# Set products one low part earlier on GpSimd, and two of VectorE's subtractions moved to GpSimd

## What was changed

In GpSimd's order the set products move from ahead of `low1(0, t)` of tiles 2, 6 and 10 to ahead of `low1(2, t)` of tiles 1, 5 and 9, and the set's low part from behind the tile's first late gather to ahead of it. GpSimd takes the low part of the second part of the layer 1 weights (8 of 14 blocks) from VectorE, between early gathers 17 and 18, and `low1(0, 0)`. 21 gathers instead of 17 come ahead of the tiles, and the late ones and the writes of the rows are spread anew.

```diff
-EARLY_GATHERS = 17
-LATE_GATHERS = (1, 1, 2, 2, 2, 2, 2, 2, 1)
-WRITES_AT = {8: 1, 9: 3, 10: 4, 11: 5, 12: 6, 13: 7, 14: 8, 15: 9}
+FIRST_GATHERS = 17
+EARLY_GATHERS = 21
+LATE_GATHERS = (1, 1, 1, 2, 2, 2, 1, 1)
+WRITES_AT = {8: 1, 9: 2, 10: 3, 11: 4, 12: 5, 13: 6, 14: 7, 15: 8}
...
-            for n in range(EARLY_GATHERS):
+            def low_weights_second():
+
+                pool.wait_ge(w1_high, 2)
+                units = slice(ROUNDED_FIRST, HALVED)
+                nc.gpsimd.tensor_tensor(w1l[:, units, :], w1s[:, units, :], w1h[:, units, :].bitcast(F32),
+                                        ALU.subtract).then_inc(w1_low[1], 1)
+
+            for n in range(FIRST_GATHERS):
+                gather(n)
+            low_weights_second()
+            for n in range(FIRST_GATHERS, EARLY_GATHERS):
                 gather(n)
             for t in range(TILES):
                 late = EARLY_GATHERS + sum(LATE_GATHERS[:t])
                 late = range(late, late + sum(LATE_GATHERS[t:t + 1]))
+                low1(0, t)
                 if t in SET_AT:
-                    products_set(SET_AT.index(t))
-                if t:
-                    low1(0, t)
+                    low_set(SET_AT.index(t))
                 for n in late[0:1]:
                     gather(n)
-                if t in SET_AT:
-                    low_set(SET_AT.index(t))
                 if t < LAST:
                     low1(1, t)
                 for n in late[1:2]:
                     gather(n)
+                if t + 1 in SET_AT:
+                    products_set(SET_AT.index(t + 1))
                 if t < LAST:
                     low1(2, t)
...
@@ VectorE
-            low_weights(slice(0, ROUNDED_FIRST))
+            low_weights_first()
             low_stack()
             for h in range(2):
                 products_spread(1, h)
             products_alone(1)
-            low_weights(slice(ROUNDED_FIRST, HALVED))
             for t in range(TILES):
...
                 if t == 0:
-                    dve.wait_ge(w1_low, 2)
+                    dve.wait_ge(w1_low[0], 1)
+                    dve.wait_ge(w1_low[1], 1)
                     dve.wait_ge(l0_done, 2)
                     products1(1, t)
-                    low1(0, t)
                     low_short(t)
```

More of the change, by code:

```diff
@@ L175, in build @@
         w1_high = sem("w1_high")
-        w1_low = sem("w1_low")
+        w1_low = [sem(f"w1_low{i}") for i in range(2)]
         xin_in = [sem(f"xin_in{t}") for t in range(SPREAD)]
@@ L612, in _, with low_weights_first @@
         def _(dve):
-            def low_weights(units):
-                dve.wait_ge(w1_high, 1 if units.start == 0 else 2)
+            def low_weights_first():
+                dve.wait_ge(w1_high, 1)
+                units = slice(0, ROUNDED_FIRST)
                 nc.vector.tensor_tensor(w1l[:, units, :], w1s[:, units, :], w1h[:, units, :].bitcast(F32),
-                                        ALU.subtract).then_inc(w1_low, 1)
+                                        ALU.subtract).then_inc(w1_low[0], 1)
             def low_stack():
@@ L904, in _ @@
                 if t == 0:
-                    pe.wait_ge(w1_low, 1)
+                    pe.wait_ge(w1_low[0], 1)
                 layer1_high(0, t)
@@ L910, in _ @@
                 if t == 0:
-                    pe.wait_ge(w1_low, 2)
+                    pe.wait_ge(w1_low[1], 1)
                 layer1_high(1, t)
```

## The computation

```python
e = jnp.stack([tbl_f[ids[:, f]] for f in 32 fields], axis=1)     # (1024, 32, 64)
hidden = e; finals = []
for i, (w, b) in enumerate([(w0, b0), (w1, b1)]):                # w0 (128, 32*32), w1 (128, 64*32)
    z = jnp.einsum('bhd,bfd->bhfd', hidden, e).reshape(B, -1, 64)
    y = jax.nn.relu(jnp.einsum('bcd,oc->bod', z, w) + b[None, :, None])
    if i == 0: hidden, direct = y[:, :64], y[:, 64:]
    else: direct = y
    finals.append(direct)
h = jnp.concatenate([jnp.concatenate(finals, axis=1).sum(-1), dense_ctx], axis=1)   # (1024, 208)
h = jnp.maximum(h @ W_top1 + b_top1, 0.0)
h = jnp.maximum(h @ W_top2 + b_top2, 0.0)
y = h @ W_top3
```

## Baseline

| | |
|---|---|
| time, median of 3 (range) | 290.71 us (290.61 to 291.71) |
| the profiled execution's time | 290.0 us |
| its span, slowest core (all cores) | 288.0 us (281.8 to 288.0) |
| TensorE busy | 264.9 us (92%) |
| VectorE busy | 239.3 us (83%) |
| GpSimd busy | 230.4 us (80%) |
| ScalarE busy | 209.9 us (73%) |

### Its profile

One profiled execution on the slowest core, in us unless ns is written; L12 is line 12 of the kernel. 1 busy time (PEld: TensorE's weight loads), 2 busy tenths in 40 slices (PEclk: granted clock), 3 DMA queues, 4 the chain that ended last, 5 costly groups with the idle time before them and its releaser, 6 DMA issues.

```text
span 288.0 us, 2947 instructions; the slowest of 8 cores (281.8 to 288.0 us)
## 1 busy us (share of the span) xinstructions
PE 264.9 (92%) x942; PEld 174.8 (61%) x942; DVE 239.3 (83%) x160; ACT 209.9 (73%) x229; POOL 230.4 (80%) x89
## 2 busy tenths in 40 slices
PE   0858797999999999999999999999999999997985
PEld 0322355485767667676658585857576767765764
DVE  0252999997999999996899998988998989895971
ACT  3041798795969696975969696959696978878433
POOL 5775008989999999999999999798979696969600
PEclk9997599999999999999999999999999999999999
DMA  6698797582178655650298483701877491000000
GB/s 141 108 270 237 228 254 189 135 262 92 32 249 274 214 183 181 184 200 0 56 356 255 138 286 94 275 27 27 308 205 208 119 270 36 0 2 0 0 0 0
DMA packets 20176, 43.91 MB, mean 152 GB/s; under 512 B 11553, under 2 KB 12210, under 8 KB 16322
## 3 DMA queue, kind: packets, MB, share of 16 engines
q1 hardware_dynamic: 17922, 40.99, 45.9%
q10 hardware_dynamic: 1216, 1.69, 2.8%
q0 software_dynamic: 1024, 1.05, 2.6%
HBM read 40.31 MB, written 2.10 MB: 147 GB/s over the span
## 4 chain that ended last, share of the span: by engine, by line
POOL 31%; issue 29%; DVE 16%; PE 11%; ACT 9%; DMA 2%; DVEq 0%; ACTq 0%; POOLq 0%
POOL zl L314 24%; DVE z L700 7%; POOL rows L305 4%; PE y L799 4%; ACT topA L493 4%; DVE zcl L694 3%; DVE topA L688 3%; ACT zh L510 3%; DMA z<-in_w 2%; PE y L873 2%; DVE zp L677 2%; ACT y L503 1%; POOL zq L332 1%; PE topA L778 1%; POOL zql L342 1%
## 5 line engine op out<-in xcount | busy, mean ns | idle before, releaser
L314 POOL TENSOR_TENSOR zl<-z,zh 128x2048 fp32r<-128x2048 f32 (+1 forms) x45 | 189.5, 4231 | 31.3 <-ACT zh L510 31.0
L700 DVE TENSOR_TENSOR z<-topA,xrot 128x2048 f32<-128x2048 f32 (+1 forms) x48 | 100.9, 2102 | 0.3 <-PE y L808 0.3
L510 ACT ACTIVATE zh<-z 128x2048 fp32r<-128x2048 f32 (+1 forms) x48 | 84.9, 1768 | 6.7 <-DVE z L700 6.4
L861 PE MATMUL y<-zh,w1h 128*128 128x512 f32 x176 | 69.6, 395 | 2.4 <-ACT zh L510 2.3
L861 PE MATMUL y<-zh,w1l 128*128 128x512 f32 x176 | 68.7, 390 | 0.0
L493 ACT ACTIVATE topA<-y,cols 32x512 f32<-32x512 f32 (+1 forms) x96 | 62.2, 648 | 3.2 <-PE y L817 0.7
L799 PE MATMUL y<-z,w 128*128 128x512 f32 x128 | 61.7, 626 | 2.8 <-ACT xrot L526 1.9
L867 PE MATMUL y<-zl,w1h 128*128 128x512 f32 x176 | 54.1, 426 | 0.5 <-POOL zl L314 0.5
L799 PEld LDWEIGHTS y<-z,w 128*128 128x128 f32 x128 | 25.4, 201 | 29.7 <-issue 26.2
L867 PEld LDWEIGHTS y<-zl,w1h 128*128 128x128 f32 x176 | 32.8, 188 | 14.2 <-issue 7.0
L516 ACT ACTIVATE zch<-topA 128x1536 fp32r<-128x1536 f32 x16 | 23.2, 1448 | 25.1 <-DVE topA L688 25.1
(11 more groups left out here) (63 smaller groups left out, 186.5 us busy)
## 6 DMA issues: line engine op xcount, KB each, us to landing
xrot<-x_rows SPq DMA_DIRECT2D x30, 1024.0 KB, 7.3
xoth<-x_rows SPq DMA_DIRECT2D x14, 256.0 KB, 5.2
x_rows<-rows SPq DMA_DIRECT2D x31, 64.0 KB, 5.7
z<-in_w ACTq DMA_DIRECT2D x1, 768.0 KB, 6.7
zps<-zqh SPq DMA_DIRECT2D x12, 64.0 KB, 2.0
rows<-in_table,table_rows POOLq DMA_INDIRECT x32, 4.2
z<-in_w SPq DMA_DIRECT2D x1, 512.0 KB
xlow<-x_rows SPq DMA_DIRECT2D x8, 64.0 KB, 4.8
```

What stands on the lines that cost most here:

```text
L314: nc.gpsimd.tensor_tensor(zl[:, i, 0:SPLITS[i], :], z[:, i, 0:SPLITS[i], :], zh[:, i, 0:SPLITS[i], :].bitcast(F32), ALU.subtract).then_inc ...
L510: nc.scalar.activation(zh[:, i, 0:SPLITS[i], :], z[:, i, 0:SPLITS[i], :], ACT.Copy).then_inc(z_high[i], 1)
L700: nc.vector.tensor_tensor(z[:, i, 0:SPLITS[i], :], hidden, x, ALU.mult).then_inc(z_made[i], 1)
L861: mm = nc.tensor.matmul(y1[:, t % 2, :], w[:, FIRST_HALVED[i] + j, :], zh[:, i, j, :], start=False, stop=False)
```

## Expected

A loop of VectorE and ScalarE was taken to bound the kernel past tile 1, GpSimd close behind. Terms: -4.86 us (tiles) + 0.3 (backlog) + 0.3 (start) = -4.3 us, giving 286.4 us, range 285.3 to 288.2.

## Timing with the edit

Change in run time: -1.4%.

| | before | after |
|---|---|---|
| time, median (range) | 290.66 us (290.14 to 291.71), 4 runs | 286.65 us (285.79 to 287.31), 4 runs |
| ratio, 95% interval | | 0.9856 (0.9817 to 0.9894) |
| the profiled execution's time, its span | 290.0 us, 288.0 us | 287.31 us, 285.5 us |
| 12 tiles on VectorE, profiled core (from tile 3's layer 0 products to tile 15's) | 183.78 us | 181.58 us |
| TensorE, VectorE, GpSimd, ScalarE busy | 264.9, 239.3, 230.4, 209.9 us | 266.0, 236.3, 235.4, 209.2 us |

The kernel became 4.0 us faster, and 286.4 us with a range of 285.3 to 288.2 us had been forecast. The total was right; its parts were not.

What follows compares the result with a forecast made beforehand.

Steps and rivals of the forecast that it cites:

- The main cause: Tiles 2, 6 and 10: ScalarE stands still 10.9 us in three waits for GpSimd's set products; made earlier, they are ready.
- 4.86 us less 0.3 us: The 12 tiles: 4.86 us lost on tiles 2, 6 and 10 come back, except 0 to 1 us, entered as 0.3.
- 14.91 us a tile: Past tile 1: the loop of VectorE and ScalarE takes 14.91 us between layer 0 products; GpSimd needs 12.61 us.
- GpSimd's backlog: Around tiles 2, 6 and 10: set work and gathers exceed 14.91 us, leaving at most about 2.9 us behind tile 5.
- room of 3 to 4 us: GpSimd's low parts may run 3 to 4 us late before VectorE rewrites their buffer or TensorE comes to them.
- The start: Ahead of the tiles: GpSimd takes two subtractions in 16.9 us of idle time, its low parts begin later; +0.3 us.
- VectorE's saved microsecond: Tile 0: VectorE drops two subtractions and gains over a microsecond, which doesn't get through to the time.
- The late single products: GpSimd's products on which tile 2's layer 0 waits: they move by some 0.35 us behind the later first low parts.

Runs made afterwards that it cites:

- the second comparison at full clock: The changed kernel timed once more with no edit, beside the kernel before: 285.76 us against 289.56 us in the median, ratio 0.9849.

## Looking back

### Why the total was right and two of its terms were wrong

**The main cause was named rightly, but it is only 2.4 us of the 4.0 us.** The kernel became 4.0 us faster (290.66 to 286.65 us), and the one part of that whose cause is shown is this: ScalarE no longer waits for GpSimd's set products. The prediction said that ScalarE stood still at tiles 2, 6 and 10 for GpSimd's set products, and that making them one low part earlier would end that. It did: 10.9 us of such waits in the kernel before, none after, and 11.0 us again with the set products alone put back. That kernel's 12 tiles took 183.7 us where the changed kernel's take 181.5, and from tile 15's layer 0 products to the end it took 43.9 us, the changed kernel 43.6 us: 2.1 + 0.3 = 2.4 us. The prediction had no term for that last 0.3 us.

**The gain was put at 4.86 us less 0.3 us, and 2.2 us came.** The 12 tiles, from VectorE's layer 0 products of tile 3 to those of tile 15, took 183.78 us, which is 4.86 us over 12 times 14.91 us, and all of that had been written down to the set. The changed kernel took 181.58 us. Two pieces were not the set's to give.
- TensorE's own work, 1.06 us at tile 2. The prediction took 14.91 us a tile as the limit and named VectorE and ScalarE as its owners. TensorE needs 14.93 us itself: in the changed kernel the chain of work that ended last lies on it alone from 142.8 us to 237 us, and it leads that chain with 47%. At tile 2 it also has a single f32 matmul of 1.05 us, which is one fp32r matmul of 0.24 us from tile 4 on. With that matmul left out tile 2 took 14.7 us instead of 15.97 us. Tiles 2 and 3 together take 31.12 us with the set products early or late. The Trainium skill, "FP8 and Floating Point Precision", section "TensorE Precision Notes", has true FP32 as four passes through the array; 1.05 against 0.24 us agrees.
- GpSimd's backlog, 1.15 us over 14.91 us at tile 7. With the set's work and two gathers, GpSimd needs more than a tile's time there and falls behind. The prediction counted that nearly right, about 2.9 us behind tile 5 (2.6 us measured), but gave it room of 3 to 4 us and so a loss near 0.3 us. The room was 1.9 us: TensorE was through with its high parts at 142.0 us and wanted the second low part then, which would have been done at 140.1 us without the backlog. TensorE waited 0.82 us; with two gathers moved away tile 7 took 14.93 us again instead of 16.06 us.

These two, 0.24 us at tile 3 and some 0.02 us on each of nine others give the 2.66 us still lost, to a few hundredths; 4.86 - 2.66 = 2.2 us.

**The start was put at +0.3 us, and 1.6 us of gain are left over (4.0 us less 2.4 us), which the prediction had nowhere.** As far as it went the argument on the start held. VectorE's saved microsecond did not get through: from its first plain products to the layer 0 products of tile 3 it takes 26.35 us on seven of eight cores before, and 26.0 to 26.7 us on seven of eight after. The late single products follow the same chain, as GpSimd's first low part of 4.6 us does begin late (43.84 instead of 42.76 us). What the prediction didn't weigh is where the gathers stand. GpSimd used to issue 18 gathers in its first stretch, and now issues 17 and waits for the rounded weights where they aren't ready. Tile 3 then begins at 55.5 to 55.8 us in the mean of a core, in seven traces of kernels with this order, where two traces of the kernel before have 57.2 and 56.0 us. With the two subtractions back on VectorE and 22 gathers in a row it is 58.3 us, and 65 us on the latest core, and that kernel takes 292.3 us, 6.5 us more than the changed kernel beside it. With the set products alone put back, and the start as changed, the cores of the die that kept its clock were still 1.7 to 2.8 us ahead of the kernel before, part of which may be fewer dips of the clock.

**What isn't settled.** No run shows the cause of those 1.6 us. That one gather fewer ahead of the weights brought them is read from the series of 17, 18 and 22 gathers; it wasn't tried alone, and the two traces with 18 differ by 1.2 us. In the first pair of traces the start gave nothing on the slowest core: tile 3 begins there at 60.31 us before and 60.27 us after. The kernel that held the gathers behind the 17th with the subtractions on VectorE had no late core, but only one execution of it was traced, and its time could only be taken at a lowered clock, so the 6.5 us were never seen to go away. What the late cores wait for the traces put down to "remote" and "issue", no named instruction, and on three of the five late cores the wait begins 3 to 4 us before the 18th gather, on the other two behind it. And on the slowest core, which makes the time, 4.2 us were gained in the second comparison at full clock, while cores whose clock never fell gained 2.8 us, close to the 2.4 us of tiles and tail. The dips lie in the start (on the slowest core of the changed kernel TensorE was granted 0.52 from 23 to 36 us and was busy for 12.1 us of them), so a late start and a dip of the clock were not told apart.

So the 286.4 us that were forecast met 286.65 us by luck: a gain of the tiles taken 2.4 us too high was made up for by 0.3 us behind the tiles and about 1.6 us elsewhere, which had not been forecast, and by a loss of 0.3 us at the start that did not come.

### What to carry to other kernels

Before all the time that a loop loses is promised to a change, ask what the next engine in the row would take: here the loops of VectorE with ScalarE and of TensorE were 0.02 us apart. A backlog must be measured against the engine that wants the late data first, which was TensorE here, and not against the one that needs the buffer again. And gathers issued ahead of the first tile can't be taken as free, even on an engine with 16.9 us of idle time: a kernel that differed from the changed one in their order and in two subtractions was 6.5 us slower, and its late cores were late ahead of the subtractions.

### What the runs showed of the hardware

- Moving a subtraction from VectorE to GpSimd costs about twice its time: 1.23 us became 2.36 us (128x1024), and 1.75 us became 3.48 us (128x1536). The Trainium skill, "GPSIMD Engine Reference", section "Elementwise — side-by-side cycle accounting", gives 4497 ns against 2293 ns for 2048 elements; the traces have 4.6 against 2.28 us for 2048 and agree.
- A core's start varies by several microseconds with the same program: tile 3 begins at 53.1 to 60.3 us in one execution of the kernel after. With 22 gathers in a row single cores begin it at 64.6 to 65.0 us, and VectorE waits up to 12.8 us in one piece.
- With TensorE as the limit a lower clock lengthens the tile: with a granted clock of 0.81 for some 15 us it takes 17.16 us instead of 14.93 us, with 3.4 us at half clock just ahead of it tile 2 takes 17.6 us instead of 15.97 us, and at a mean of 0.86 on a whole die most tiles take 17.59 us, in the kernel before and in the edited kernels alike.
